# An interaction network on eight cores: SyncE stores tile 1, plain weights are loaded in place, all weight splitting goes into the head, and VectorE makes one quarter of h2

## The chip, the cores and the metric

One Trainium2 chip, all 8 cores, each with its own 256 rows of the batch of 2048 and no exchange between them. The metric is device microseconds of the slowest core. TensorE is called PE, VectorE DVE, ScalarE ACT, GpSimd POOL and SyncE SP below.

## The reference, cut to what matters

```python
e = jnp.stack([tbl_0[ids[:, 0]], ..., tbl_38[ids[:, 38]]], axis=1)      # 2048 x 39 x 16
h = x = e
for i in range(3):                        # W_i: (39 * Fk) x 128, Fk = 39, 64, 64
    out = relu(einsum('bfd,bgd,fgs->bsd', x, h, W_i.reshape(39, Fk, 128)) + b_i)
    if i != 2:
        h, direct = out[:, :64], out[:, 64:]
    else:
        direct = out
    outs.append(direct)
tower = concatenate(outs, axis=1).sum(-1)  # 2048 x 256
# then relu(concat(tower, dense) @ W_top1 + b), relu(. @ W_top2 + b), . @ W_top3
```

## The kernel before, in words

A core's 256 rows are cut into nine tiles, j = 0 to 8: 16 rows, seven times 32, 16 again. With the 16 embedding words of a row a full tile has 512 columns, the first and the last have 256. A product z of two fields, column by column, is made on DVE (`products`, L569), and PE contracts it with a chunk of 128 weight rows. Layer 0 has 7 chunks of 117 rows (`x_pairs`); layers 1 and 2 have 20 chunks of 128 rows each (`x_wide` times one of two banks, A for the first ten chunks, B for the others). A bank of 128 rows holds 32 outputs of the layer before, four times over: ACT makes it with four copies of 32x512 out of the accumulator (`finish`, L780), so that one h takes 2 x 4 copies and one more for the direct half (L770).

`PLAN` cuts each layer into units. A "full" unit is multiplied in plain float32 (L660). A "pool" or "own" unit is split: ACT rounds z to a high part (`round_z`, L759), POOL ("pool") or DVE ("own") makes the low part (`make_lo`, L371), and PE multiplies high by high, high by low (L649) and low by high (L637). For that the weights of the split chunks are also kept in two parts. In each tile the order on PE is layer 1 of tile j, layer 0 of tile j + 1, layer 2 of tile j. ACT's order is written out: the roundings of layer 1 and of layer 0, then the first five copies of h2 (`FINISHES_AT_ONCE`), then the roundings of layer 2 with the late copies between them (`LATE_FINISH`). DVE makes products of layer 1, of layer 0 of the next tile, the two sums of the tile before (L581), then the products of layer 2.

The input takes this way. POOL gathers embedding rows with indirect DMAs (L408): 5 for tile 0, 10 for a full tile, 5 for the last. The rows are stored to `x_rows` in DRAM (`store_fields`, L395), the first 20 fields are copied behind the last (`wrap_rows`, L399), and SP loads from there `x_base` (L450), `x_pairs` (L456, 6 DMAs, 1.6 MB) and `x_wide` (L462, 4 DMAs, 2.6 MB for a full tile). SP's program for j = 0 to 7 is: base and pairs of tile j + 1, wide of tile j + 1, then store, wait and wrap of tile j + 2. All of it goes through SP's one queue. Two things lie outside: tile 1 is stored and wrapped from ACT's queue (L836 to L841), and after the wrap of tile 2 SP loads the weights of the top layers (`load_top`, 7 DMAs, 1.1 MB).

W1 and W2 come in two DMAs of 1280 KB each into the staging tile `top`. ACT copies the chunks of full units to `w_full`, and rounds those of split units into `w_hi` (L794); DVE makes `w_lo` (L528). All of W1 and half of W2 is done in the head, the rest of W2 among the work of tile 0. In the head POOL issues the 25 gathers of tiles 0 to 2 in one row.

Of the kernel before, what the change touches and what calls it, by code (L numbers as in the profile page):

```python
# [34 lines left out]
P = 128  # L35
# [65 lines left out]
FINISHES = 2 * QUARTERS + 1  # L101
# [60 lines left out]
W2_FIRST_UNITS = [u for u, _, c1 in units(2) if 2 * c1 <= WIDE_CHUNKS + 2]  # L162
# [65 lines left out]
STORES = [len(store_parts(j)) + (0 if j else len(wrap_parts(j))) for j in range(TILES)]  # L228


def build(nc, t):
    with ExitStack() as ctx:
# [20 lines left out]
        b0 = sb("b0", [P, 1])  # L253
        b1 = sb("b1", [P, 1])
        b2 = sb("b2", [P, 1])
# [8 lines left out]
        def chunk_rows(words):  # L264
# [4 lines left out]
        assert 2 * WIDE_CHUNKS * P <= X_SLOTS * TILE and 2 * PAIR_CHUNKS * P <= Z_RING["pool"] * UNIT["pool"] * TILE  # L269
        w_raw = [chunk_rows(stage0[:, 0:PAIR_CHUNKS * P]),  # L270
                 chunk_rows(stage[:, 0:WIDE_CHUNKS * P]), chunk_rows(stage[:, WIDE_CHUNKS * P:2 * WIDE_CHUNKS * P])]
# [33 lines left out]
        w_full_made = [sem(f"w{l}_full_made") for l in range(3)]  # L305
# [12 lines left out]
        x_again_made = sem("x_again_made")  # L318
        out0 = sem("layer0_out")
# [54 lines left out]
        def wait_weights(eng, layers):  # L374

            for l in layers:
                eng.wait_ge(w_full_made[l], len(units(l)) - len(split_units(l)))
                eng.wait_ge(w_lo_made[l], len(split_units(l)))
# [23 lines left out]
        @block.gpsimd  # L402
        def _(pool):
            def gather(j, groups):

                for g in groups:
                    column = FIRST_GATHER[j] + g
                    pool.indirect_dma_start(  # L408
                        out=rows[:, j % AHEAD, g * DIM:(g + 1) * DIM], out_offset=None, in_=t["tables"],
                        in_offset=bass.IndirectOffsetOnAxis(ap=table_row[:, column:column + 1].bitcast(U32), axis=0),  # L410
                    ).then_inc(gathered[j % AHEAD] if j else first_gathered[g], 16)


            pool.wait_ge(ids_loaded, 16)
            nc.gpsimd.tensor_tensor(table_row[:, :], ids_and_starts[:, 0, :], ids_and_starts[:, 1, :], ALU.add
                                    ).then_inc(table_rows_made, 1)
            pool.wait_ge(table_rows_made, 1)
            for j in range(AHEAD):
                gather(j, range(GATHERS[j]))
            if EARLY_LO:  # L420
                pool.wait_ge(lo_made["pool"], EARLY_LO)

            for j in range(TILES):
                los = [(l, u) for l, u in ORDER if kind_of(l, u) == "pool" and not (l == 0 and j == LAST)]
                if j + AHEAD < TILES:
                    pool.wait_ge(x_stored[j % AHEAD], 16 * in_slot(j, STORES))
                for i, (layer, u) in enumerate(los):
                    if not lo_on_vector(j + (layer == 0), layer, u):
                        make_lo(pool, j + (layer == 0), layer, u)
                    if j + AHEAD < TILES:  # L430
                        gather(j + AHEAD, gathers_at(j + AHEAD, i))

        @block.sync
        def _(sp):
# [24 lines left out]
            def load_wide(j, t0, t1, done):  # L459

                for q in range(QUARTERS):
                    sp.dma_start(wide_of(j, t0, t1)[q * QUARTER:(q + 1) * QUARTER],  # L462
                                 window(j, q * X_SLOTS, [[0, QUARTER]], t0, t1)).then_inc(done, 16)
# [45 lines left out]
        def _(dve):  # L509
# [9 lines left out]
            def weights_lo(layer, first=0, end=None):  # L519

                r = slice(0, P if layer else PAIR_ROWS)
                for done, u in enumerate(split_units(layer)):
                    if u < first or (end is not None and u >= end):
                        continue
                    _, c0, c1 = units(layer)[u]
                    slots = weight_slots(layer, c0, c1)
                    dve.wait_ge(w_hi_made[layer], done + 1)
                    nc.vector.tensor_tensor(w_lo[layer][r, slots, :], w_raw[layer][r, c0:c1, :],  # L528
                                            w_hi[layer][r, slots, :].bitcast(F32), ALU.subtract
                                            ).then_inc(w_lo_made[layer], 1)  # L530

            weights_lo(0)
            weights_lo(1)
            weights_lo(2, end=len(W2_FIRST_UNITS))

            def products(j, layer, owed=None):
# [3 lines left out]
                for u, c0, c1 in units(p):  # L540
# [7 lines left out]
                    if layer and c0 in (0, X_SLOTS):  # L548
                        finished = 2 * QUARTERS if c0 else QUARTERS
                        dve.wait_ge(out0 if layer == 1 else out1, FINISHES * j + finished)  # L550
# [38 lines left out]
            def sum_layers01(j):  # L589
                dve.wait_ge(out0, FINISHES * (j + 1))  # L590
                dve.wait_ge(out1, FINISHES * (j + 1))
# [6 lines left out]
            for j in range(TILES):  # L598
# [3 lines left out]
                if j == 0:  # L602
                    weights_lo(2, first=len(W2_FIRST_UNITS))
# [7 lines left out]
                if owed:  # L611
                    make_lo(dve, *owed)
                owed = products(j, 2)
# [6 lines left out]
        def _(pe):  # L620
# [96 lines left out]
            for j in range(TILES):  # L717
                if j:
                    pe.wait_ge(out1, FINISHES * j)
# [5 lines left out]
                if j < LAST:  # L725
                    pe.wait_ge(out0, FINISHES * (j + 1))
# [8 lines left out]
                if j == LAST:  # L735
                    pe.wait_ge(out1, FINISHES * TILES)
# [7 lines left out]
        def _(act):  # L744
# [17 lines left out]
            def finish(j, layer, step):  # L762
# [3 lines left out]
                if step == 2 * QUARTERS:  # L766
                    if j >= 2:
# [3 lines left out]
                                         bias=bias[HALF:P, :]).then_inc(done, 1)  # L771
# [3 lines left out]
                if layer == 0 and step == QUARTERS and j:  # L775
                    wait_a_used(act, j - 1, 2)
                part, q = divmod(step, QUARTERS)
# [3 lines left out]
                                     bias=bias[src, :]).then_inc(done, 1)  # L781

            def finish2(j):
# [3 lines left out]
                nc.scalar.activation(direct2[:, 0:COLS[j]], acc2[:, 0:COLS[j]], ACT.Relu, bias=b2[:, :]).then_inc(out2, 1)  # L787

            def weight_hi(layer, u):

                _, c0, c1 = units(layer)[u]
                r = slice(0, P if layer else PAIR_ROWS)
                full = kind_of(layer, u) == "full"
                nc.scalar.activation((w_full if full else w_hi)[layer][r, weight_slots(layer, c0, c1), :],  # L794
                                     w_raw[layer][r, c0:c1, :], ACT.Copy
                                     ).then_inc((w_full_made if full else w_hi_made)[layer], 1)
# [22 lines left out]
            for l in (1, 2):  # L819
                act.dma_start(w_raw[l][:, :, :], t[f"W{l}"].rearrange("r (c s) -> r c s", s=P)).then_inc(w_loaded[l], 16)  # L820
            for b, src in ((b0, t["b0"]), (b1, t["b1"]), (b2, t["b2"])):
                act.dma_start(b[:, :], src.rearrange("(p o) -> p o", o=1)).then_inc(biases_loaded, 16)
            act.wait_ge(w0_added, 1)
            for u, _, _ in units(0):
                weight_hi(0, u)
# [7 lines left out]
            for u in W2_FIRST_UNITS:  # L833
                weight_hi(2, u)
            act.wait_ge(biases_loaded, 16 * 3)
# [8 lines left out]
            w2_owed = [u for u, _, _ in units(2) if u not in W2_FIRST_UNITS]  # L844
            for j in range(TILES):
                for i, u in enumerate(split_units(1)):
# [7 lines left out]
                    if w2_owed:  # L854
                        weight_hi(2, w2_owed.pop(0))
                while w2_owed:
                    weight_hi(2, w2_owed.pop(0))
# [75 lines left out]
```

## Time and profile before

| | |
|---|---|
| median of 3 runs | 378.77 us (375.97 to 379.69) |
| the profiled execution's span, slowest core | 376.4 us |
| spans of the eight cores | 367.1 to 376.4 us |
| busy share PE, DVE, ACT, POOL | 86%, 76%, 65%, 69% |
| moved by DMA | 42.89 MB, mean 114 GB/s |

The span runs from the first to the last instruction of a core. The profiled execution has no time of its own beside its span; the median of the runs stands 2.4 us above that span. "Busy" of PE is modelled, so its share says little of how near to its limit it works.

### The profile page before, as it was taken

The numbers are of one execution on the slowest core, as the hardware profiler recorded it, in microseconds if no ns is written. First come the engines' busy times: TensorE is split into PE (matmuls) and PEld (weight loads), VectorE is DVE, ScalarE is ACT, GpSimd is POOL, SyncE is SP. The second block draws the span as 40 slices with busy tenths as digits, with TensorE's granted clock in tenths as the row PEclk, the third lists the DMA queues.
The fourth block names the chain that finished last, engine by engine and source line by source line (L and its number), as shares of the span: only waits on it lengthen the run. The fifth ranks groups of instructions, "written<-read, shape, count | busy, mean of one in ns | idle before, by whom it ended". The sixth has DMA issues, their size and how long they took to land.

```text
span 376.4 us, 4946 instructions; the slowest of 8 cores (367.1 to 376.4 us)
## 1 busy us (share of the span) xinstructions
PE 323.0 (86%) x1201; PEld 216.7 (58%) x1201; DVE 284.8 (76%) x299; ACT 243.6 (65%) x368; POOL 259.9 (69%) x181
## 2 busy tenths in 40 slices
PE   0065198897499999999999999999999999699997
PEld 0043085654266665666665666666665567459686
DVE  0321298893699979998999898989998997887610
ACT  0620647952599469947985797689759973974821
POOL 4776057888099969997999799767865575555410
PEclk9985569999699999999999999999999999999996
DMA  6765599389939957874686749463923140000000
GB/s 183 207 114 102 134 182 199 45 221 176 192 42 183 218 91 172 178 146 81 141 175 118 136 79 209 83 165 72 215 47 105 51 90 2 0 1 3 0 0 2
DMA packets 22945, 42.89 MB, mean 114 GB/s; under 512 B 15445, under 2 KB 17710, under 8 KB 20818
## 3 DMA queue, kind: packets, MB, share of 16 engines
q1 hardware_dynamic: 17622, 38.33, 47.5%
q0 software_dynamic: 2560, 0.66, 3.5%
q10 hardware_dynamic: 2735, 3.58, 3.5%
q8 instruction: 11, 0.18, 0.2%
q14 instruction: 17, 0.14, 0.1%
HBM read 41.89 MB, written 0.97 MB: 114 GB/s over the span
## 4 chain that ended last, share of the span: by engine, by line
PE 61%; DMA 13%; ACT 9%; issue 7%; SPq 7%; DVE 2%; ACTq 0%; POOL 0%; DVEq 0%; POOLq 0%
PE bank L660 25%; PE bank L649 22%; PE bank L637 11%; DMA x_rows<-embedding_rows 6%; ACT bank L780 5%; DMA x_pairs<-x_rows 4%; ACT z_hi_pool L759 3%; SPq L456 3%; DMA embedding_rows<-in_tables,table_row 2%; SPq L462 2%; PE bank L696 2%; DVE z_pool L569 1%; SPq L450 1%; PE bank L683 1%; DMA ids_and_starts<-in_ids_and_starts 1%
## 5 line engine op out<-in xcount | busy, mean ns | idle before, releaser
L371 POOL TENSOR_TENSOR z_lo_pool<-z_pool,z_hi_pool 128x1024 fp32r<-128x1024 f32 (+4 forms) x96 | 182.1, 1904 | 68.4 <-ACT z_hi_pool L759 59.0
L660 PE MATMUL bank<-z_full,w_full 128*128 128x512 f32 (+6 forms) x318 | 134.0, 558 | 0.0
L759 ACT ACTIVATE z_hi_pool<-z_pool 128x1024 fp32r<-128x1024 f32 (+4 forms) x98 | 82.6, 859 | 55.9 <-DVE z_pool L569 53.7
L780 ACT ACTIVATE bank<-bank,b 32x512 f32<-32x512 f32 (+1 forms) x144 | 85.9, 597 | 35.7 <-remote 17.8
L569 DVE TENSOR_TENSOR z_pool<-x_wide,bank 128x1024 f32<-128x1024 f32 (+2 forms) x90 | 83.7, 954 | 18.9 <-ACT bank L780 18.8
L408 POOL DMA_INDIRECT embedding_rows<-in_tables,table_row x80 | 77.2, 965 | 29.7 <-DVE z_lo_pool L371 14.0
L660 PEld LDWEIGHTS bank<-z_full,w_full 128*128 128x128 f32 (+3 forms) x318 | 61.1, 194 | 46.4 <-issue 41.4
L649 PE MATMUL bank<-z_hi_pool,w_hi 128*128 128x512 f32 (+5 forms) x169 | 71.1, 425 | 8.1 <-ACT z_hi_pool L759 7.6
L569 DVE TENSOR_TENSOR z_full<-x_wide,bank 128x1536 f32<-128x1536 f32 (+5 forms) x45 | 70.7, 1570 | 0.7 <-PE bank L660 0.6
L649 PE MATMUL bank<-z_hi_pool,w_lo 128*128 128x512 f32 (+5 forms) x169 | 62.3, 373 | 0.0
L637 PE MATMUL bank<-z_lo_pool,w_hi 128*128 128x512 f32 (+5 forms) x169 | 60.9, 429 | 0.3 <-POOL z_lo_pool L371 0.3
L371 DVE TENSOR_TENSOR z_lo_own<-z_own,z_hi_own 128x1024 fp32r<-128x1024 f32 (+4 forms) x53 | 50.3, 950 | 10.5 <-ACT z_hi_own L759 9.7
L649 PE MATMUL bank<-z_hi_own,w_hi 128*128 128x512 f32 (+3 forms) x88 | 34.7, 397 | 17.7 <-ACT z_hi_own L759 17.6
L569 DVE TENSOR_TENSOR z_own<-x_wide,bank 128x1024 f32<-128x1024 f32 (+2 forms) x45 | 41.3, 917 | 11.1 <-ACT bank L780 9.3
L759 ACT ACTIVATE z_hi_own<-z_own 128x1024 fp32r<-128x1024 f32 (+4 forms) x53 | 42.5, 803 | 8.5 <-DVE z_own L569 7.3
L649 PEld LDWEIGHTS bank<-z_hi_pool,w_hi 128*128 128x128 f32 (+2 forms) x169 | 32.4, 192 | 25.1 <-issue 20.8
L637 PEld LDWEIGHTS bank<-z_lo_pool,w_hi 128*128 128x128 f32 (+2 forms) x169 | 31.4, 190 | 15.1 <-issue 10.8
L649 PEld LDWEIGHTS bank<-z_hi_pool,w_lo 128*128 128x128 f32 (+2 forms) x169 | 32.7, 193 | 7.8 <-issue 3.6
L649 PE MATMUL bank<-z_hi_own,w_lo 128*128 128x512 f32 (+3 forms) x88 | 33.1, 379 | 0.0
L649 PEld LDWEIGHTS bank<-z_hi_own,w_hi 128*128 128x128 f32 (+1 forms) x88 | 17.1, 195 | 25.8 <-issue 23.6
L637 PE MATMUL bank<-z_lo_own,w_hi 128*128 128x512 f32 (+3 forms) x88 | 26.9, 370 | 0.0
L569 DVE TENSOR_TENSOR z_full<-x_pairs,bank 117x1536 f32<-117x1536 f32 (+2 forms) x11 | 15.5, 1410 | 10.7 <-DMA x_pairs<-x_rows 4.5
(38 smaller groups left out, 159.8 us busy)
## 6 DMA issues: line engine op xcount, KB each, us to landing
x_wide<-x_rows SPq DMA_DIRECT2D x28, 640.0 KB
x_pairs<-x_rows SPq DMA_DIRECT2D x21, 390.0 KB
x_pairs<-x_rows SPq DMA_DIRECT2D x21, 156.0 KB
top<-in_W ACTq DMA_DIRECT2D x2, 1280.0 KB
x_base<-x_rows SPq DMA_DIRECT2D x21, 78.0 KB
embedding_rows<-in_tables,table_row POOLq DMA_INDIRECT x80
x_wide<-x_rows SPq DMA_DIRECT2D x4, 320.0 KB
x_pairs<-x_rows SPq DMA_DIRECT2D x6, 195.0 KB
```

The lines of the kernel that those rows point to most:

```text
L371: eng.tensor_tensor(lo[r], z_of(kind, n)[r, m, cols], hi[r].bitcast(F32), ALU.subtract).then_inc(lo_made[kind], 1)
L408: pool.indirect_dma_start(out=rows[:, j % AHEAD, g * DIM:(g + 1) * DIM], out_offset=None, in_=t["tables"], in_offset=bass.IndirectOffsetOn ...
L450: sp.dma_start(x_base[g * FIELDS:(g + 1) * FIELDS, 0:COLS[j]], dram(j, 0, [[COLS[j], FIELDS], [1, COLS[j]]])).then_inc(base_loaded, 16)
L456: sp.dma_start(chunks_of(x_pairs, j, c0, c1)[g * FIELDS:(g + 1) * FIELDS], window(j, shift(0, g), [[COLS[j], FIELDS]], c0, c1)).then_inc(d ...
L462: sp.dma_start(wide_of(j, t0, t1)[q * QUARTER:(q + 1) * QUARTER], window(j, q * X_SLOTS, [[0, QUARTER]], t0, t1)).then_inc(done, 16)
L569: nc.vector.tensor_tensor(out, fields, by, ALU.mult).then_inc(made[kind], 1)
L637: ins = nc.tensor.matmul(acc[:, cols], w_of[r, w, :], z[r, c - c0, :], start=False, stop=(final and c == c1 - 1))
L649: nc.tensor.matmul(acc[:, cols], part[layer][r, w, :], z_hi[kind][r, n % HI_RING[kind], c - c0, cols], start=(c == 0 and part is w_hi), st ...
L660: ins = nc.tensor.matmul(acc[:, cols], w_of, z_full[r, n % FULL_RING, c - c0, cols], start=(c == 0), stop=(final and c == c1 - 1))
L696: ins = nc.tensor.matmul(top2_bank[m][:, cols], wt2[:, k, m * P:(m + 1) * P], act1[:, k, cols], start=(k == 0), stop=(k == steps - 1))
L759: nc.scalar.activation(z_hi[kind][r, n % HI_RING[kind], m, 0:COLS[j]], z_of(kind, n)[r, m, 0:COLS[j]], ACT.Copy).then_inc(hi_made[kind], 1)
L780: nc.scalar.activation(h[q * QUARTER:(q + 1) * QUARTER, cols], acc[src, cols], ACT.Relu, bias=bias[src, :]).then_inc(done, 1)
```

## The change

- **h2's last quarter of bank A.** ACT makes three of the four copies of A (`A_COPIES[1]` = 3). DVE copies rows 0 to 31 of the bank to rows 96 to 127, once ACT's first copy is there, and waits for its own copy (`h2_copied`) before the first product of layer 2. `FINISHES_AT_ONCE` goes from 5 to 4 (three of A, one of B).
- **Weights.** The host puts the split chunks of W1 and W2 (13 and 12 of 20) ahead of the plain ones. Plain chunks are loaded by a DMA of their own straight into `w_full`; split chunks are rounded and subtracted in two pieces for each layer, all in the head. The three biases come in one DMA.
- **Tile 1** is stored and wrapped by SP, behind the twelve loads of `x_wide` of tile 0, and no longer by ACT.
- **Gathers.** Of tile 2's ten gathers only five are issued in the head; the other five are issued one behind each of POOL's first five places in tile 0, beside the gathers of tile 3 that are there already.
- **Top weights** are loaded at j = 2, behind the wrap of tile 4, and not at j = 0.

```diff
-FINISHES_AT_ONCE = QUARTERS + 1
-LATE_FINISH = ((("h2", 5),), (("h2", 6),), (("h2", 7),), (("h2", 8), ("h1", 0)),
+A_COPIES = (QUARTERS, QUARTERS - 1)
+FINISHES_AT_ONCE = QUARTERS
+LATE_FINISH = ((("h2", 4),), (("h2", 5),), (("h2", 6),), (("h2", 7), ("h1", 0)),
...
+HI_PIECES = {1: ((0, 5), (5, SPLIT_CHUNKS[1])), 2: ((0, SPLIT_CHUNKS[2] // 2), (SPLIT_CHUNKS[2] // 2, SPLIT_CHUNKS[2]))}
...
+EARLY_OF_TILE2 = GATHERS[2] // 2
...
-            for j in range(AHEAD):
-                gather(j, range(GATHERS[j]))
+            gather(0, range(GATHERS[0]))
+            gather(1, range(GATHERS[1]))
+            gather(2, range(EARLY_OF_TILE2))
...
+                late = list(range(EARLY_OF_TILE2, GATHERS[2])) if j == 0 else []
                 for i, (layer, u) in enumerate(los):
                     if not lo_on_vector(j + (layer == 0), layer, u):
                         make_lo(pool, j + (layer == 0), layer, u)
+                    if late:
+                        gather(2, [late.pop(0)])
...
+            store_fields(1)
+            wait_stored(1)
+            wrap_rows(sp, 1)
             for j in range(LAST):
                 wait_z_made(sp, j, 0)
-                if j == 0:
-                    wait_stored(1)
...
-                if j == 0:
+                if j == 2:
                     wait_weights(sp, (1, 2))
                     load_top()
...
-                if j == 0:
-                    weights_lo(2, first=len(W2_FIRST_UNITS))
...
+                dve.wait_ge(out1, FINISHES[1] * j + 1)
+                h2 = h_bank[h_place(j, H2_A)]
+                nc.vector.tensor_copy(h2[(QUARTERS - 1) * QUARTER:P, 0:COLS[j]], h2[0:QUARTER, 0:COLS[j]]
+                                      ).then_inc(h2_copied, 1)
                 owed = products(j, 2)
...
-            for l in (1, 2):
-                act.dma_start(w_raw[l][:, :, :], t[f"W{l}"].rearrange("r (c s) -> r c s", s=P)).then_inc(w_loaded[l], 16)
+            load_split_weights(act, 1)
+            load_plain_weights(act, 1)
+            load_split_weights(act, 2)
+            load_plain_weights(act, 2)
+            act.dma_start(biases[:, :], t["biases"]).then_inc(biases_loaded, 16)
             act.wait_ge(w0_added, 1)
...
+            act.wait_ge(w_loaded[1], 16)
+            wide_weights_hi(nc.scalar, 1, 0)
             for part in wrap_parts(0):
                 wait_first_gathers(act, part)
                 store_part(act, 0, part).then_inc(x_stored[0], 16)
-            act.wait_ge(w_loaded[1], 16)
-            for u, _, _ in units(1):
-                weight_hi(1, u)
+            wide_weights_hi(nc.scalar, 1, 1)
             act.wait_ge(w_loaded[2], 16)
...
-            act.wait_ge(gathered[1], 16 * GATHERS[1])
-            for part in store_parts(1):
-                store_part(act, 1, part).then_inc(x_stored[1], 16)
-            act.wait_ge(x_stored[1], 16 * STORES[1])
-            wrap_rows(act, 1)
-            for step in range(FINISHES):
+            for step in range(FINISHES[0]):
                 finish(0, 0, step)
```

## Rows read from the trace of the kernel before

**Rows 1.** The page: its head.

```profile
span 376.4 us, 4946 instructions; the slowest of 8 cores (367.1 to 376.4 us)
```

**Rows 2.** Spans and granted TensorE clock of the cores: one of the other die.

```profile
core 7: 373.5 us, clock 0.959
```

**Rows 3.** Chain that ended last, core 1, 171.9 to 181: start, us, what.

```profile
173.00 0.64 ACT bank L780
...
175.00 0.66 ACT bank L780
...
177.98 1.07 ACT z_hi_pool L759
```

**Rows 4.** Timeline of PE, core 1, where layer 2 begins.

```profile
178.07 0.40 PE L649 MATMUL bank<-z_hi_pool,w_hi 128*128 128x512 f32 x1
178.31 0.40 PE L649 MATMUL bank<-z_hi_pool,w_lo 128*128 128x512 f32 x1
179.19 0.47 PE L649 MATMUL bank<-z_hi_pool,w_hi 128*128 128x512 f32 x1 [0.48 <-ACT z_hi_pool L759]
```

**Rows 5.** Timeline of DVE, core 1, the same place.

```profile
173.00 1.27 DVE L581 TENSOR_REDUCE tower<-direct 128x32 f32<-128x512 f32 x2
175.82 1.82 DVE L569 TENSOR_TENSOR z_pool<-x_wide,bank 128x512 f32<-128x512 f32 x2 [1.54 <-ACT bank L780]
```

**Rows 6.** Busy time by engine, core 1, one period.

```profile
173.00:209.50 36.50, 36.02 (x125) 22.73 (x124) 34.11 (x33) 28.18 (x38) 32.62 (x22) 1.00 0.65 132
```

**Rows 7.** Timeline of DVE, core 1, layer 2 of the last tile.

```profile
349.85 1.02 DVE L569 TENSOR_TENSOR z_pool<-x_wide,bank 128x256 f32<-128x256 f32 x2 [4.29 <-ACT bank L780]
```

**Rows 8.** Timeline of DVE, core 7: the two waits for pairs.

```profile
55.46 1.23 DVE L569 TENSOR_TENSOR z_own<-x_pairs,bank 117x1024 f32<-117x1024 f32 x1 [2.89 <-DMA x_pairs<-x_rows]
...
92.34 1.23 DVE L569 TENSOR_TENSOR z_own<-x_pairs,bank 117x1024 f32<-117x1024 f32 x1 [6.02 <-DMA x_pairs<-x_rows]
```

**Rows 9.** Timeline of SP's DMA issues, core 7.

```profile
45.19 16.42 SPq L395 DMA_DIRECT2D x_rows<-embedding_rows  x2
68.54 0.57 SPq L399 DMA_DIRECT2D x_rows<-x_rows  x1
...
74.56 3.45 SPq L456 DMA_DIRECT2D x_pairs<-x_rows  x6
...
104.41 0.47 SPq L399 DMA_DIRECT2D x_rows<-x_rows  x1
...
108.15 2.61 SPq L456 DMA_DIRECT2D x_pairs<-x_rows  x6
```

**Rows 10.** Core 7, issue to landing: ACT's store, wide of tile 0, gathers 40-58, top.

```profile
DMA to landing us min/median/max: 4.4/4.7/5.0
...
DMA to landing us min/median/max: 5.9/6.5/8.0
...
DMA to landing us min/median/max: 10.7/11.2/13.1
...
DMA to landing us min/median/max: 5.3/5.9/6.1
```

**Rows 11.** Chain of core 7, 60 to 100: the store of tile 2.

```profile
45.79 22.69 DMA x_rows<-embedding_rows
```

**Rows 12.** Timeline of POOL, core 7, its first work of tile 0.

```profile
45.31 0.94 POOL L408 DMA_INDIRECT embedding_rows<-in_tables,table_row  x1 [9.29 <-DVE z_lo_pool L371]
47.41 1.30 POOL L371 TENSOR_TENSOR z_lo_pool<-z_pool,z_hi_pool 128x512 fp32r<-128x512 f32 x1 [1.16 <-ACT z_hi_pool L759]
```

**Rows 13.** Timelines of ACT and DVE, core 7: layer 0's end, W2's low parts.

```profile
37.00 3.62 ACT L780 ACTIVATE bank<-bank,b 32x256 f32<-32x256 f32 x8 [12.77 <-DMA x_rows<-embedding_rows]
...
49.82 1.62 DVE L528 TENSOR_TENSOR w_lo<-top,w_hi 128x256 fp32r<-128x256 f32 x3
```

**Rows 14.** SP's issues in a late tile, core 1: store, then wrap.

```profile
277.02 0.92 SPq L395 DMA_DIRECT2D x_rows<-embedding_rows  x2
279.07 0.47 SPq L399 DMA_DIRECT2D x_rows<-x_rows  x1
```

More of the change, by code:

```diff
@@ L160, with split_chunks_first @@
 FIRST_WIDE = list(zip([0] + FIRST_ENDS[:-1], FIRST_ENDS))
-W2_FIRST_UNITS = [u for u, _, c1 in units(2) if 2 * c1 <= WIDE_CHUNKS + 2]
+HI_PIECES = {1: ((0, 5), (5, SPLIT_CHUNKS[1])), 2: ((0, SPLIT_CHUNKS[2] // 2), (SPLIT_CHUNKS[2] // 2, SPLIT_CHUNKS[2]))}
+def split_chunks_first(layer):
+    plain = [c for u, c0, c1 in units(layer) for c in range(c0, c1) if kind_of(layer, u) == "full"]
+    return [c for c in range(CHUNKS[layer]) if c not in plain] + plain
 assert all(X_SLOTS in (c1 for _, _, c1 in units(l)) for l in (1, 2))
@@ L252, in build @@
         w_lo = [sb(f"w{l}_lo", [P, SPLIT_CHUNKS[l], P], F32R) for l in range(3)]
-        b0 = sb("b0", [P, 1])
-        b1 = sb("b1", [P, 1])
-        b2 = sb("b2", [P, 1])
+        biases = sb("biases", [P, 3])
+        b0, b1, b2 = (biases[:, l:l + 1] for l in range(3))
         bt1 = sb("bt1", [P, TOP1 // P])
@@ L268, in build @@
         stage0 = z_pool[:, :, :, :].rearrange("p r u n -> p (r u n)")
-        assert 2 * WIDE_CHUNKS * P <= X_SLOTS * TILE and 2 * PAIR_CHUNKS * P <= Z_RING["pool"] * UNIT["pool"] * TILE
+        assert sum(SPLIT_CHUNKS[1:]) * P <= X_SLOTS * TILE and 2 * PAIR_CHUNKS * P <= Z_RING["pool"] * UNIT["pool"] * TILE
         w_raw = [chunk_rows(stage0[:, 0:PAIR_CHUNKS * P]),
-                 chunk_rows(stage[:, 0:WIDE_CHUNKS * P]), chunk_rows(stage[:, WIDE_CHUNKS * P:2 * WIDE_CHUNKS * P])]
+                 chunk_rows(stage[:, 0:SPLIT_CHUNKS[1] * P]),
+                 chunk_rows(stage[:, SPLIT_CHUNKS[1] * P:(SPLIT_CHUNKS[1] + SPLIT_CHUNKS[2]) * P])]
         w0_mirror = chunk_rows(stage0[:, PAIR_CHUNKS * P:2 * PAIR_CHUNKS * P])
@@ L304, in build @@
         w_hi_made = [sem(f"w{l}_hi_made") for l in range(3)]
-        w_full_made = [sem(f"w{l}_full_made") for l in range(3)]
+        w0_full_made = sem("w0_full_made")
+        w_full_loaded = {l: sem(f"w{l}_full_loaded") for l in (1, 2)}
         w_lo_made = [sem(f"w{l}_lo_made") for l in range(3)]
@@ L457, in load_pairs, with load_wide @@
                                      window(j, shift(0, g), [[COLS[j], FIELDS]], c0, c1)).then_inc(done, 16)
-            def load_wide(j, t0, t1, done):
-                for q in range(QUARTERS):
+            def load_wide(j, t0, t1, done, quarters=range(QUARTERS)):
+                for q in quarters:
                     sp.dma_start(wide_of(j, t0, t1)[q * QUARTER:(q + 1) * QUARTER],
@@ L517, in _ @@
             dve.wait_ge(w0_added, 1)
[L519 to L534, printed above, removed]
+            for done, u in enumerate(split_units(0)):
+                _, c0, c1 = units(0)[u]
+                slots = weight_slots(0, c0, c1)
+                dve.wait_ge(w_hi_made[0], done + 1)
+                nc.vector.tensor_tensor(w_lo[0][r, slots, :], w_raw[0][r, c0:c1, :],
+                                        w_hi[0][r, slots, :].bitcast(F32), ALU.subtract).then_inc(w_lo_made[0], 1)
+            for layer in (1, 2):
+                for piece in range(len(HI_PIECES[layer])):
+                    wide_weights_lo(nc.vector, layer, piece)
             def products(j, layer, owed=None):
@@ L765, in finish @@
                 cols = slice(0, COLS[j])
-                if step == 2 * QUARTERS:
+                copies_a = A_COPIES[layer]
+                if step == copies_a + QUARTERS:
                     if j >= 2:
@@ L774, in finish @@
                     wait_accumulated(act, j, layer)
-                if layer == 0 and step == QUARTERS and j:
+                if layer == 0 and step == copies_a and j:
                     wait_a_used(act, j - 1, 2)
-                part, q = divmod(step, QUARTERS)
+                part, q = (0, step) if step < copies_a else (1, step - copies_a)
                 h = h_bank[h_place(j, ((H1_A, H1_B), (H2_A, H2_B))[layer][part])]
@@ L786, in finish2, with first_weight_hi @@
                     act.wait_ge(sums[1], j)
[L787 to L796, printed above, removed]
+                nc.scalar.activation(direct2[:, 0:COLS[j]], acc2[:, 0:COLS[j]], ACT.Relu, bias=b2).then_inc(out2, 1)
+            def first_weight_hi(u):
+                _, c0, c1 = units(0)[u]
+                r = slice(0, PAIR_ROWS)
+                full = kind_of(0, u) == "full"
+                nc.scalar.activation((w_full if full else w_hi)[0][r, weight_slots(0, c0, c1), :],
+                                     w_raw[0][r, c0:c1, :], ACT.Copy
+                                     ).then_inc(w0_full_made if full else w_hi_made[0], 1)
             def top1_relu(part):
```

68 lines of the change are left out of this document (41 added, 27 removed).

## The prediction

> **What bounds the kernel now.** I read the head of the page first: the slowest core's span is 376.4 us [rows 1]. The page gives no other time of that execution, and the median of the runs, 378.77, stands 2.4 us above it. I take differences from the trace and put them on the median. Then I read the chain that ended last, and after it the engines' timelines where the chain changes engine.
>
> From about 100 us to 340 us the kernel runs with a fixed period. In the stretch from 173 to 209.5 PE is busy 36.02 us of 36.5, DVE 34.11 and ACT 28.18 [rows 6], so PE is full but for one gap. The gap is where layer 2 begins. PE ends the first unit with matmuls that start 0.24 us apart (178.07, 178.31), and the next starts at 179.19, 0.88 us later [rows 4]: about 0.65 us is lost, for the high part of the second unit. The chain shows what that waited for [rows 3]: ACT makes the four copies of h2's bank A from 173.00 to 175.66, DVE's first product of layer 2 starts at 175.82, ACT rounds the second unit from 177.98 on. DVE stood idle for 1.54 us before that product [rows 5]. This pattern stands six times in the chain, from 136.5 to 318.9 us, always with the same four copies.
>
> The stage before 100 us has another bound. Core 7, of the other die, has a span of 373.5 us [rows 2]. Its DVE waits twice for `x_pairs`: 2.89 us for tile 1 and 6.02 us for tile 2 [rows 8]. What leads to the second wait is SP's queue: the store of tile 2, issued from 45.19 on, lands 22.69 us later, behind wide of tile 1; then come wrap at 68.54, the seven top loads, base, and pairs only at 74.56 [rows 9, 11].
>
> **h2's quarter on DVE.** One copy of 32x512 leaves ACT's run ahead of the first product; the copies of [rows 3] start 0.67 us apart (173.00 to 175.00 is three of them). DVE's added copy waits for ACT's first, done at 173.64, and stands behind DVE's two sums, which end at 174.27 [rows 5]; nothing but the products of layer 2 is queued behind it. The trace has no copy on DVE from bank to bank. The nearest rows are ACT's copy of the same shape, 0.64 us [rows 3], and the two sums with a pass over 512 columns each, 1.27 together [rows 5]; so 0.6 to 1.3. I take 0.65, the row with the same shape. Then it ends at 174.9, ACT's third copy at 175.0, and the product starts at 175.16. A copy of 1.3 would end at 175.6 and leave 0.1 of the 0.66. DVE's own load grows from 34.1 to 34.8 of a period of 35.8, which still fits. Everything that ACT and DVE do after it moves up by 0.66, and PE's gap of 0.65 goes; what is late next is PE itself, which then works without a gap. So 6 x 0.65 = 3.9 us. In the last tile the copies have 256 columns, and DVE waits 4.29 us for them [rows 7]; the top layers run beside it, but the chain goes through ACT there too: 0.4 us more. Sum: 4.3, bounds 0.6 (6 x 0.1) and 5.0 (tile 1 too, if it no longer waits for its input).
>
> **Weights.** DVE loses 1.62 us of low parts within tile 0 [rows 13] and ACT some roundings; both then wait for pairs of tile 1 anyway [rows 8], so this gives nothing by itself. In the head they stand in time that both engines spend waiting for `x_rows`. If the first piece of W1 landed late, ACT's store of the wrapped rows of tile 0 would be behind it: 0 to 1 us, I take 0. The biases are nothing.
>
> **ACT freed of tile 1's store.** ACT waits 12.77 us before the copies of layer 0 and starts them at 37.00 [rows 13], held by the store's landing and not by PE. How long PE had been done no row shows; I put it at 1 us at most, and it is hidden by the same wait for pairs.
>
> **SP stores tile 1.** The store now stands behind wide of tile 0 in SP's queue, and SP waits for it before base and pairs of tile 1. From ACT it landed in 4.4 to 5.0 us, while wide took 5.9 to 8.0 [rows 10]: behind wide it is 0 to 3.6 us later. I take 1, since most of wide had been moved when the rows were there. Pairs of tile 1 and all behind them on SP shift by that. The Trainium skill, DMA: Bandwidth & Descriptors, section on queues, rings and completion order, says that a DMA engine takes turns between the queues it has work for, and drains one queue in order. This speaks against the move, as the store loses its turn beside wide. The trace bears it out in size: 22.69 us for a store behind a full wide in the same queue [rows 11].
>
> **Five late gathers.** POOL reached its first work of tile 0 at 45.31 with one gather of 0.94 [rows 12]. Now three gathers stand ahead of the first low part and two between each of the next. Starting at 44.3 (that 1 us sooner), with 1.1 us for a gather and 1.3 for a low part or less [rows 12], the last gather of tile 2 is issued at about 56.5. POOL's own delay of some 3 us is hidden by the wait for pairs of tile 1. But gathers issued in this stretch took 10.7 to 13.1 us to land [rows 10], so these are there at 67.2 to 69.6, and only then can SP issue the store. Before, that store was already in the queue and landed at 68.5. In a late tile store and landing take 2.05 us (277.02 to 279.07) [rows 14]; beside other traffic ACT's took 4.4 to 5.0, and there are two to issue. So the rows are there at 69.3 to 75.2, 0.8 to 6.7 later than 68.5. If the gathers land sooner, the store goes in behind wide and loses nothing. Bounds 0 and 6.7; I take 3, which holds the 1 us of the paragraph before in it.
>
> **Top loads moved.** From wrap to the first pair takes 6.02 us for tile 2 and 3.74 for tile 3 (104.41 to 108.15) [rows 9]: 2.3 to 6.0 saved, and I take 2.5. Their 1.1 MB also leave the DMA engines; they landed in 5.3 to 6.1 us [rows 10], mostly before pairs were issued, so 0 to 3 us of pairs' transfer, I take 1. At j = 2 the loads stand ahead of base and pairs of tile 4, which have over 20 us until they are used; that costs nothing, and up to 5 if that cover were gone.
>
> **The sum.** Pairs of tile 2 land 3 - 2.5 - 1 = 0.5 us earlier, which counts fully while DVE waits for them. With the 4.3 of h2: 4.8 us. 378.8 - 4.8 = 374.0.
>
> **Rivals.**
> *The head gains too.* If wide of tile 1, not the gathers, still sets when the store lands, the 3 us fall away: 4.3 + 3.5 + 0.6 for tile 1 = 8.4, 370.4 us. For it: the store took 22.69 us because of that queue. Against it: the gathers' landing times.
> *The late gathers hold the input.* At the upper bounds the store of tile 2 lands 6.7 us later, SP saves the least, 2.3, and bytes nothing: +4.4 in the head. With wide of tile 1 late by 3.6 as well, and store and gathers both behind it, +8. Against the 4.3 of h2 this ends at +0.1 to +3.7, 378.9 to 382.5; I price it at 380. It decides from a landing of the store at 68.5 + 3.5 + 4.3 = 76.3 us on. The rule on turns of queues named above gives this case its first part: by it the store of tile 1 costs up to the 3.6 us.
> *h2's copy brings nothing*, because DVE's copy takes 1.3 us or waits behind the sums: 0.6 + 0.5 = 1.1, 377.7 us. For it: DVE has the higher load. Against: it stands idle at this very place in each period.
>
> **How the numbers follow.** Forecast 374.0, chance 0.54; head gains too 370.4, 0.21; late gathers 380, 0.13; no gain from the copy 377.7, 0.12. One per cent is 3.8 us, which is about what a measurement of this kernel can tell from no change. The forecast's own spread, 371.5 to 376.5, lies on both sides of 375.0: two thirds of it count as faster. So faster 0.36 + 0.21 + 0.01 = 0.58, slower 0.08, same 0.34. The range leaves out the ends of the first two rivals: 368.5 to 379.5.
>
> **What the profile would show.** In each period DVE's copy with about 0.65 us, the product 0.16 us behind ACT's third copy, PE without a gap at the start of layer 2, and a period of 35.8 in place of 36.5. In the head the store of tile 2 issued by SP at 67 us or later, not 45; pairs of tile 2 issued 3 to 4 us behind the wrap; DVE's wait for them 5 to 6.5 us on core 7. I would be wrong if PE's gap moved to another place in the period, or if the head shifted by more than 3 us either way.

## The result and the profile after

| | before | after |
|---|---|---|
| median of the runs, slowest core | 379.23 us (375.97 to 381.32, 4 runs) | 366.55 us (364.64 to 367.72, 4 runs) |
| profiled execution: span of the slowest core | 376.4 us | 365.0 us |

The ratio is 0.968, 95% interval 0.962 to 0.974: about 12.2 us less, where 4.8 were forecast. The direction was right, the size was not. A second set of runs of the same kernel gave 365.83 us and 0.965 (0.960 to 0.970). Ratios, and the mean spans further down, leave out the runs in which the cores of one die were slower than the other's at a lower clock; medians are of all runs.

The head of the page after, answering to [rows 1]:

```profile
span 365.0 us, 4925 instructions; the slowest of 8 cores (357.1 to 365.0 us)
```

**From 100 us on it went as forecast.** DVE, core 1, where layer 2 begins (timeline: start, us, engine, line, operation, tiles, idle before and what ended it), answering to [rows 5]:

```profile
164.22 1.27 DVE L620 TENSOR_REDUCE tower<-direct 128x32 f32<-128x512 f32 x2
165.53 0.70 DVE L652 COPY bank<-bank 32x512 f32<-32x512 f32 x1
166.41 1.82 DVE L608 TENSOR_TENSOR z_pool<-x_wide,bank 128x512 f32<-128x512 f32 x2 [0.18 <-DVE bank L652]
```

The copy takes 0.70 us; the product starts 0.18 us behind it, and DVE's 1.54 us of idling are gone. PE at the same place, answering to [rows 4]:

```profile
169.27 0.40 PE L690 MATMUL bank<-z_hi_pool,w_hi 128*128 128x512 f32 x1
169.50 0.40 PE L690 MATMUL bank<-z_hi_pool,w_lo 128*128 128x512 f32 x1
169.78 0.47 PE L690 MATMUL bank<-z_hi_pool,w_hi 128*128 128x512 f32 x1
```

The second unit starts 0.28 us behind the first and not 0.88. Busy time of the engines (PE, PEld, DVE, ACT, POOL, then granted clock, DMA share, GB/s), core 1, one period, answering to [rows 6]:

```profile
136.50:172.30 35.80, 35.80 (x124) 22.75 (x123) 34.75 (x34) 27.43 (x37) 32.24 (x22) 1.00 0.83 180
```

PE is busy 35.80 of 35.80 us, and DVE's load has grown by 0.64.

**The rest came out of the head.** SP's issues on core 7, answering to [rows 9]:

```profile
30.80 1.04 SPq L434 DMA_DIRECT2D x_rows<-embedding_rows  x2
34.83 0.57 SPq L438 DMA_DIRECT2D x_rows<-x_rows  x1
...
37.09 2.64 SPq L499 DMA_DIRECT2D x_pairs<-x_rows  x6
...
63.22 1.02 SPq L434 DMA_DIRECT2D x_rows<-embedding_rows  x2
66.05 0.47 SPq L438 DMA_DIRECT2D x_rows<-x_rows  x1
66.62 1.46 SPq L493 DMA_DIRECT2D x_base<-x_rows  x3
68.29 2.62 SPq L499 DMA_DIRECT2D x_pairs<-x_rows  x6
```

The store of tile 2 is now issued at 63.22 us and not at 45.19, but it takes 1.02 us and not 16.42, and its wrap follows at 66.05, 2.5 us sooner than before. From the wrap to the first pair it is 2.24 us instead of 6.02. DVE, core 7, answering to [rows 8]:

```profile
50.00 1.23 DVE L608 TENSOR_TENSOR z_own<-x_pairs,bank 117x1024 f32<-117x1024 f32 x1 [1.02 <-DMA x_pairs<-x_rows]
...
83.04 1.23 DVE L608 TENSOR_TENSOR z_own<-x_pairs,bank 117x1024 f32<-117x1024 f32 x1 [0.32 <-DMA x_pairs<-x_rows]
```

Tile 2's product starts 9.3 us earlier on this core, with a wait of 0.32 us where 5 to 6.5 were forecast; on the other seven the wait is 0 to 3.4 us. Over the eight cores the product starts at 91.5 us before and 84.9 after (means), so 6.6 us come from the head. Of these the wrap is 0.5 earlier, the step from wrap to first pair 3.7 shorter (6.2 to 2.5), and the step from first pair to product 2.4 shorter (17.1 to 14.7). From the product to the end it is 280.5 us before and 276.3 after (means): 4.2. The prediction had named a shift of the head by more than 3 us as a sign that it is wrong.

### The profile page after: what moved, and what is told of

It reads as the page before. It is cut to its first block, busy times and chain, and to the rows that moved or that the text cites. A ratio compares the mean times of both kernels' runs of the same rounds, so it can differ in the third digit from the quotient of the medians.

```text
span 365.0 us, 4925 instructions; the slowest of 8 cores (357.1 to 365.0 us)
## 1 busy us (share of the span) xinstructions
PE 322.3 (88%) x1201; PEld 216.5 (59%) x1201; DVE 288.3 (79%) x297; ACT 235.3 (64%) x343; POOL 260.0 (71%) x181
## 4 chain that ended last, share of the span: by engine, by line
PE 62%; issue 13%; DMA 8%; SPq 5%; ACT 4%; DVE 4%; POOL 3%; DVEq 0%; ACTq 0%; POOLq 0%
PE bank L701 25%; PE bank L690 22%; PE bank L678 11%; DMA x_pairs<-x_rows 4%; PE bank L724 3%; ACT z_hi_pool L800 2%; SPq L505 2%; DMA embedding_rows<-in_tables,table_row 2%; SPq L499 2%; DVE z_pool L608 2%; DMA x_rows<-x_rows 2%; POOL z_lo_pool L384 1%; PE bank L737 1%; ACT bank L822 1%; POOL embedding_rows L447 1%
## 5 line engine op out<-in xcount | busy, mean ns | idle before, releaser
L822 ACT ACTIVATE bank<-bank,biases 32x512 f32<-32x512 f32 (+1 forms) x135 | 80.5, 597 | 28.9 <-PE bank L678 13.6
L447 POOL DMA_INDIRECT embedding_rows<-in_tables,table_row x80 | 77.6, 970 | 28.9 <-DVE z_lo_pool L384 13.1
L690 PE MATMUL bank<-z_hi_pool,w_hi 128*128 128x512 f32 (+5 forms) x169 | 73.3, 438 | 4.7 <-ACT z_hi_pool L800 4.6
L690 PE MATMUL bank<-z_hi_pool,w_lo 128*128 128x512 f32 (+5 forms) x169 | 64.1, 383 | 0.0
L690 PEld LDWEIGHTS bank<-z_hi_pool,w_lo 128*128 128x128 f32 (+2 forms) x169 | 33.5, 198 | 8.2 <-issue 3.9
```

Source lines behind the costliest of these rows:

```text
L447: pool.indirect_dma_start(out=rows[:, j % AHEAD, g * DIM:(g + 1) * DIM], out_offset=None, in_=t["tables"], in_offset=bass.IndirectOffsetOn ...
L690: nc.tensor.matmul(acc[:, cols], part[layer][r, w, :], z_hi[kind][r, n % HI_RING[kind], c - c0, cols], start=(c == 0 and part is w_hi), st ...
L822: nc.scalar.activation(h[q * QUARTER:(q + 1) * QUARTER, cols], acc[src, cols], ACT.Relu, bias=bias[src]).then_inc(done, 1)
```

## The experiments

Sixteen kernels, each timed beside the kernel before. The slowest core of eight is a noisy measure, so the table has a second one: the span averaged over all eight cores and all runs compared, with the standard error of that row alone. By it the kernel before is at 371.4 (30 runs), the changed kernel at 360.4 (9 runs): 11.0 us less. Where a kernel starts from the changed one, "against" means 360.4; where it starts from the kernel before, 371.4.

These standard errors are too small for a comparison between sets of runs, which ran at different times and on different chips: the changed kernel itself gave 361.0 in its first set and 359.9 in the second, and the kernel before gave 371.1 to 371.8 in four. So a difference of 1 us or less in the last column is not shown.

| kernel | ratio to before (95%) | mean span | against its base |
|---|---|---|---|
| changed kernel again | 0.965 (0.960 to 0.970) | 359.9 ± 0.1 | |
| top loads back at j = 0 | 0.987 (0.981 to 0.993) | 367.3 ± 0.3 | +6.9 |
| ten gathers in the head | 0.962 (0.955 to 0.969) | 359.7 ± 0.2 | -0.7 |
| ACT stores tile 1 | 0.963 (0.959 to 0.968) | 361.1 ± 0.3 | +0.8 |
| both of these | 0.966 (0.962 to 0.971) | 359.8 ± 0.3 | -0.6 |
| h2 by ACT alone | 0.983 (0.978 to 0.989) | 365.6 ± 0.3 | +5.2 |
| old weights | 0.971 (0.964 to 0.978) | 362.3 ± 0.3 | +1.9 |
| seven tiny loads early | 0.968 (0.960 to 0.976) | 362.4 ± 0.1 | +2.0 |
| two large loads early | 0.983 (0.975 to 0.991) | 365.5 ± 0.6 | +5.1 |
| three word loads early | 0.965 (0.960 to 0.970) | 361.4 ± 0.3 | +1.0 |
| top loads ahead of tile 2's store | 0.982 (0.977 to 0.987) | 364.7 ± 0.4 | +4.3 |
| no wrap for tiles 1 and 2 | 0.967 (0.964 to 0.971) | 360.2 ± 0.2 | -0.2 |
| the same, ten gathers in the head | 0.968 (0.965 to 0.972) | 359.2 ± 0.2 | -1.2 |
| before, top loads at j = 2 | 0.983 (0.977 to 0.989) | 366.1 ± 0.3 | -5.3 |
| before, h2's copy | 0.994 (0.988 to 0.999) | 368.1 ± 0.3 | -3.3 |
| before, new weights | 0.991 (0.987 to 0.995) | 369.5 ± 0.2 | -2.0 |

### Putting parts back, one at a time

The base again. 

> The changed kernel once more, as the base for the three that each take one part out of it. Every theory expects what it gave before: a ratio to the kernel before of about 0.968, and the second product of tile 2's layer 0 starting 6 to 9 us earlier than before on every core.

**Top loads.**

```diff
-                if j == 2:
+                if j == 0:
                     wait_weights(sp, (1, 2))
                     load_top()
```

> The changed kernel with the seven top loads back behind tile 2's wrap, at j = 0. By the prediction's price the loads cost 2.5 us of issue and 1 of bytes: 3.5 us over the changed kernel, pairs of tile 2 issued 5 to 6 us behind the wrap in place of 2.24. Rival, the top loads were the whole surplus of the head: 7 to 8 us over it, nearly back at the old starts of tile 2. Rival, DVE no longer waits for tile 2's pairs for long (0.3 us on core 7 in the changed kernel), so there is slack elsewhere and it costs 2 us or less on the cores whose wait is short.

7.8 us by the medians (373.66 against 365.83), 6.9 by the mean spans. SP on core 1:

```profile
66.69 0.47 SPq L438 DMA_DIRECT2D x_rows<-x_rows  x1
67.42 0.40 SPq L516 DMA_DIRECT2D wt<-in_Wt  x1
67.87 1.01 SPq L516 DMA_DIRECT2D bt<-in_bt  x2
68.93 0.47 SPq L517 DMA_DIRECT2D top<-in_Wt  x1
69.44 0.48 SPq L518 DMA_DIRECT2D top<-in_Wt  x1
69.97 0.49 SPq L519 DMA_DIRECT2D top<-in_Wt  x1
70.50 0.98 SPq L520 DMA_DIRECT2D top<-in_dense  x1
71.59 1.60 SPq L493 DMA_DIRECT2D x_base<-x_rows  x3
73.32 3.00 SPq L499 DMA_DIRECT2D x_pairs<-x_rows  x6
```

DVE on the same core:

```profile
91.86 1.23 DVE L608 TENSOR_TENSOR z_own<-x_pairs,bank 117x1024 f32<-117x1024 f32 x1 [7.96 <-DMA x_pairs<-x_rows]
```

Pairs are issued 6.63 us behind the wrap, and the product starts 18.54 us behind the first of them. In the run of the changed kernel beside it these are 2.12 and 14.80. Over the eight cores: wrap to pairs 6.5 against 2.3, pairs to product 16.7 against 14.6. So issue costs 4.2 us and the transfer 2.2; the wrap itself was 0.7 earlier in this profile, and tile 2's product starts 5.6 later.

**Gathers and tile 1's store.**

```diff
-EARLY_OF_TILE2 = GATHERS[2] // 2
+EARLY_OF_TILE2 = GATHERS[2]
```

> The changed kernel with all ten gathers of tile 2 in the head. The prediction's term: late gathers cost 3 us, so this should be 3 us faster than the changed kernel, with tile 2's store back in the queue behind wide and landing at about 62 instead of 66. Rival, the late gathers are what emptied the queues in the head: then the store and wrap of tile 1 and the first landings of tile 0 come later again, and this is 3 to 5 us slower than the changed kernel.

Tile 1's store leaves SP's place behind wide of tile 0 and goes to ACT, ahead of its copies out of layer 0:

```diff
-            store_fields(1)
-            wait_stored(1)
-            wrap_rows(sp, 1)
+            act.wait_ge(gathered[1], 16 * GATHERS[1])
+            for part in store_parts(1):
+                store_part(act, 1, part).then_inc(x_stored[1], 16)
+            act.wait_ge(x_stored[1], 16 * STORES[1])
+            wrap_rows(act, 1)
```

> The changed kernel with tile 1's store and wrap on ACT again, before it finishes layer 0 of tile 0. By the prediction the move to SP costs 1 us and ACT's 1 us is hidden, so this is the same or 1 us faster. Rival, ACT stood in wait_ge for the store while layer 0 of tile 0 was already there to finish, and everything of tile 0's layer 1 was held: then this is 2 to 5 us slower, with ACT's first copy out of layer 0 at 37 to 41 us in place of 34.7.

Both together:

> The changed kernel with both the ten gathers in the head and tile 1's store on ACT, each of which cost nothing when put back alone. If both terms of the prediction are nothing, this is the changed kernel's time within 1 us. Rival, each covers for the other: with both back ACT starts its copies of tile 0 at 35 to 42 us again, as in the four kernels that have both, and this is 2 to 4 us slower.

None of the three moves the time by more than 0.8 us in the table. Late gathers do cost something locally: with all ten in the head the wrap of tile 2 comes at 65.7 us (mean of the cores) instead of 67.4. But there DVE no longer waits for pairs of tile 2 (mean wait 0.1 us), so the product starts only 0.9 us sooner (83.4 instead of 84.3); the rest meets DVE's own work, as core 1 shows:

```profile
80.82 1.21 DVE L608 TENSOR_TENSOR z_pool<-x_pairs,bank 117x1024 f32<-117x1024 f32 x1
81.95 1.22 DVE L608 TENSOR_TENSOR z_own<-x_pairs,bank 117x1024 f32<-117x1024 f32 x1
```

**h2.** The table A_COPIES back at 4 and 4, DVE's copy and its wait gone.

> The changed kernel with all four copies on ACT: 4.3 us over the changed kernel, about 370, PE's gap of 0.65 us back at each start of layer 2. Rival: the weights and the head carry more than their share, and this costs 2 us or less.

5.2 us. On core 1 a stretch of 36.5 us holds the old work again, with PE's gap in it:

```profile
173.00:209.50 36.50, 36.01 (x125) 22.81 (x124) 34.10 (x32) 28.18 (x38) 32.91 (x22) 1.00 0.78 161
```

**Weights.** The kernel before with every part of the change but this one.

> The changed kernel with weights and biases as before: whole W1 and W2 loaded, unit by unit copied and rounded by ACT, the last low parts made by DVE within tile 0, three bias loads. The weights alone gave 3.5 us on the kernel before, so one theory expects 3 to 4 us over the changed kernel. Rival, the prediction's: DVE waits 2 to 6 us for tile 1's pairs in the changed kernel, which hides all of it: the same time.

1.9 us by the mean spans. (The 3.5 us in this expectation were the difference of two medians; the mean spans of the same runs, next section, give 2.0.) The slowest core's ratio, 0.971, is 0.003 to 0.006 above the two of the changed kernel, which its interval does not tell from nothing.

### Parts alone on the kernel before

> The kernel before with one edit: the top loads go to j = 2. Putting them back early cost the changed kernel 7.8 us, so the theory that they alone were the head's surplus expects 6 to 8 us less than before (0.979 to 0.984), with pairs of tile 2 issued 2.2 us behind the wrap. Rival: in the kernel before tile 2's store still waits behind the wide loads of tile 1, and the gain comes only together with another of the edits: 3.5 us or less, the price of the prediction.

> The kernel before with DVE's copy of h2's last quarter and nothing else: the forecast's term, 4.3 us less (0.989), all of it from 100 us on. Rival: with a late input for tile 2 or PE at a lower clock the copy gives 1 us or nothing.

> The changed kernel with top loads, gathers, tile 1's store and h2's copies all as before: the new weights and biases alone. The prediction: no change, 1.000 of before. Rival: the wait for tile 1's pairs does not hide them all (the stretch from tile 1's first pairs to the need of tile 2's was 2 us shorter in the changed kernel), and they give 1 to 2 us.

5.3, 3.3 and 2.0 us: together 10.6 of the 11.0, which leaves 0.4 for gathers and store. Against the kernel before as timed in their own set the three give 5.7, 3.7 and 2.3, and the whole change 11.4 in its second set, so what is left is nothing that these runs can tell from zero. Top loads and h2 cost more when put back (6.9 and 5.2) than they gave alone, so the parts do not add exactly.

The profiles separate h2 from the head, at one execution each. From the start of tile 2's product to the end of the span (mean of the eight cores) it takes 275.5 to 277.6 us in the fourteen profiles with DVE's copy, and 279.8 to 281.0 in the four without: 4.0 us between the two averages, whatever the head does.

### What of the top loads costs

```diff
+                if j == 0:
+                    wait_weights(sp, (1, 2))
+                    for i in range(7):
+                        sp.dma_start(wt1_dense[i:i + 1, :], t["Wt1"][2 * P + i:2 * P + i + 1, :]).then_inc(rows_tried, 16)
```

> The changed kernel, plus seven tiny loads (one row of 2 KB each) where the seven top loads stood before the change; the real ones stay at j = 2. Only the issue time is back. Theory: SP's issue of seven loads takes about 4 us (0.4 to 0.5 each by the trace of the kernel with the loads early), and with 0 to 2 us of slack at tile 2's pairs this costs 2.5 to 4 us of the 7.8. Rival: the issue is hidden, as the queue in front of the pairs is full anyway, and this costs nothing.

In the next two, load_top is cut in two parts and one of them goes to j = 0: wt1 and wt2, or wt3, bt1 and bt2.

> The changed kernel with only the two large top loads early (1.05 MB, two issues, 1 us), the five others at j = 2. Theory of bytes: tile 2's pairs stand behind a megabyte in the same queue at the 140 to 210 GB/s that the head moves, 5 to 7 us, less the slack: 4 to 6 us of the 7.8. The prediction's price for bytes and two issues: 1.7 us.

> The changed kernel with only the three loads of single words early (1,024 packets of 4 bytes, three issues, 1.4 us), the four others at j = 2. If the small packets cost what large ones cost, they are the surplus: 3 us or more. Otherwise only their issue counts, less the slack: 0 to 1.4 us.

| means of 8 cores, us | wrap to pairs | pairs to product |
|---|---|---|
| changed kernel | 2.3 | 14.6 |
| seven tiny loads | 4.8 | 15.1 |
| two large loads | 3.5 | 17.7 |
| three word loads | 3.7 | 15.8 |
| all seven | 6.5 | 16.7 |

The large loads are most of it: 1.05 MB lengthen the transfer by 3.1 us and SP's part by 1.2, and the spans by 5.1 (from three runs). The words and the mere issues cost 1 to 2 us of span. The three rows are not parts of a sum: the seven tiny loads hold the issues of all seven, so those of the large ones and of the words are in two rows, and 8.1 us in place of 6.9 is no surprise.

**Does the place matter?**

```diff
+                if j == 0:
+                    wait_weights(sp, (1, 2))
+                    load_top()
                 if j + 2 < TILES:
                     store_fields(j + 2)
```

> The changed kernel with the top loads at j = 0 again, but ahead of tile 2's store and not behind its wrap: right behind the wide loads of tile 1, where SP then waits for the late gathers anyway. The DMA engines of the changed kernel are at 0.17 to 0.48 of their time from 60 to 68 us. If what costs is that pairs of tile 2 stand behind a megabyte, most of the 7.8 us goes and this is 0 to 2 us over the changed kernel. Rival, any byte ahead of tile 2's input costs its time wherever it stands: 5 us or more over it.

4.3 us: 2.6 less than behind the wrap, far from nothing. SP on core 7:

```profile
45.02 9.31 SPq L517 DMA_DIRECT2D top<-in_Wt  x1
54.37 0.47 SPq L518 DMA_DIRECT2D top<-in_Wt  x1
54.89 9.41 SPq L519 DMA_DIRECT2D top<-in_Wt  x1
64.34 1.50 SPq L520 DMA_DIRECT2D top<-in_dense  x1
67.01 1.08 SPq L434 DMA_DIRECT2D x_rows<-embedding_rows  x2
71.53 0.47 SPq L438 DMA_DIRECT2D x_rows<-x_rows  x1
```

I had taken the idle stretch behind 60 us for free. Two of SP's issues take over 9 us here, but SP is done with the top loads at 65.84 and then stands idle until 67.01; on every core there are 1.2 to 1.8 us between them and the store. What the store waits for there are the late gathers. From issue to landing, core 7, in the changed kernel and here:

```profile
DMA to landing us min/median/max: 9.2/11.2/12.1
...
DMA to landing us min/median/max: 13.4/14.4/15.5
```

And the DMA engines (share and GB/s are the last two columns) from 60 to 66 us, in the same order:

```profile
60.00:66.00 6.00, 6.00 (x38) 5.27 (x37) 4.56 (x7) 5.44 (x11) 5.49 (x6) 1.00 0.24 27
...
60.00:66.00 6.00, 6.00 (x34) 4.89 (x33) 3.81 (x7) 5.41 (x11) 5.63 (x6) 0.99 0.99 154
```

So the megabyte fills the stretch in which the gathers land. Over the eight cores the store is issued 12.8 us behind the last gather of tile 2 and not 11.5, at 65.5 us instead of 64.5 (second set); the wrap follows it after 4.4 us instead of 2.9, and tile 2's product starts 3.1 us later.

### The serial step that is left

```diff
                     store_part(sp, j, part).then_inc(x_stored[j % AHEAD], 16)
+                if 0 < j < WRAPPED_FROM:
+                    for part in wrap_parts(j):
+                        store_part(sp, j, part).then_inc(x_stored[j % AHEAD], 16)
```

WRAPPED_FROM is 3, and the wraps of tiles 1 and 2 go.

> The changed kernel, but the wrapped rows of tiles 1 and 2 are stored straight from embedding_rows by SP, with the other two parts of the store, and the copy from DRAM to DRAM is left for tiles 3 on. In the head a wrap costs 2.1 us from its issue to the first pair (34.3 to 36.4, and 66.1 to 68.3), a third store 0.5. DVE waits 2 to 6 us for pairs of tile 1 and 0 to 3 for those of tile 2, so 1.5 us earlier there: 1 to 2 us less than the changed kernel. Rival: the DMA engines are full from 36 us on and pairs land no sooner, or 640 small packets slow the store: no change.

> The same with all ten gathers of tile 2 in the head. With them DVE did not wait for pairs of tile 2 at all, so only tile 1 is left to gain: 1 to 2 us below the changed kernel, at best 2 us below the run with the gathers alone.

No gain that the slowest core shows (366.69 and 366.39 us); the second is 1.2 us lower in the mean span, about as much as the changed kernel's two sets differ. Pairs of tile 2 were issued 1.1 us earlier than in the changed kernel's run (68.7 against 69.7), and took 15.1 us to the product instead of 14.6. Neither is shown to be faster than the changed kernel.

## Why the prediction missed

**"Top loads moved": 2.5 us of issue and 1 of bytes.** This is the largest miss: 3.5 us taken, 5.3 (alone) to 6.9 (put back) measured. Both terms were short. The issue I took as the difference of two intervals from wrap to pairs, 6.02 and 3.74 [rows 9]. The rows in between, which I left aside, had the answer. SP on core 7 of the kernel before, tiles 2 and 3:

```profile
69.38 0.40 SPq L473 DMA_DIRECT2D wt<-in_Wt  x1
...
72.44 0.52 SPq L477 DMA_DIRECT2D top<-in_dense  x1
73.07 1.38 SPq L450 DMA_DIRECT2D x_base<-x_rows  x3
...
104.98 1.47 SPq L450 DMA_DIRECT2D x_base<-x_rows  x3
```

For tile 2, base starts 4.5 us behind the wrap, for tile 3 0.6: the loads take 4.0 us. Tile 3's longer interval lies behind base, which ends at 106.45, 1.7 us ahead of the first pair. The bytes I let fall to 1 us because the loads landed in 5.3 to 6.1 us [rows 10], "mostly before pairs were issued". What counted was the rate. While pairs move, the DMA engines are full. Core 1 of the changed kernel's second run, before and while the pairs land (the last two columns are the DMA share and GB/s):

```profile
60.00:68.00 8.00, 7.81 (x50) 6.84 (x49) 6.90 (x10) 7.70 (x14) 7.45 (x7) 1.00 0.22 32
...
72.00:83.00 11.00, 11.00 (x39) 6.74 (x37) 9.42 (x9) 5.41 (x8) 10.49 (x8) 1.00 1.03 195
```

The same stretch with the top loads back:

```profile
72.00:76.00 4.00, 4.00 (x15) 2.25 (x13) 3.88 (x5) 1.69 (x4) 3.86 (x3) 1.00 0.95 268
76.00:92.00 16.00, 10.47 (x37) 6.52 (x35) 5.79 (x6) 3.73 (x5) 11.49 (x9) 0.96 1.02 202
```

At 195 GB/s the 1.1 MB are 5.6 us, at the 268 of the first stretch 4.1. Of these 2.2 to 3.1 us appeared as longer transfer; that the rest moved under SP's issues is an inference. The Trainium skill, DMA: Bandwidth & Descriptors, section Bandwidth, says that with both cores of an HBM domain streaming each gets about 358 GB/s. The trace does not reach that where pairs and wide land: 195 to 202 GB/s with the engines full.

**"Five late gathers": the store of tile 2 lands 3 us later.** It landed earlier: SP issued the store at 63.22, not at 67 or later, and the wrap came 2.5 us earlier on core 7 and 0.5 on the mean of the cores. That the gathers hold the store was right, but the price was not. POOL issued the last of the five at 53.98 us, not at 56.5:

```profile
53.98 0.95 POOL L447 DMA_INDIRECT embedding_rows<-in_tables,table_row  x1 [0.16 <-issue]
```

It started 1.4 us sooner than I took (42.95, not 44.3), and the low parts in between were shorter. On core 7 the last gather had landed after 9.2 us, by SP's store at 63.22; but that is the best of the eight cores, whose mean is 11.4 (9.2 to 14.1), inside the 10.7 to 13.1 of [rows 10]. The mean store is issued at 64.9 us. The other error is the place it was compared with: with all ten gathers in the head the wrap comes at 65.7, and not at the 68.5 of the kernel before, since the rest of the change had moved that too. The local price of late gathers is 1.7 us (wrap at 67.4 against 65.7), of which 0.9 reaches the product, and in the end no cost is shown: both parts put back give -0.6 us.

**"Weights": nothing.** Measured were 2.0 us alone and 1.9 put back. The step that failed is "both then wait for pairs of tile 1 anyway": it was read on core 7, where DVE waits 2.89 us [rows 8]. On cores 0 to 3 of the same trace that wait is 0 to 0.6 us. DVE on core 1, the slowest:

```profile
53.85 2.26 DVE L528 TENSOR_TENSOR w_lo<-top,w_hi 128x256 fp32r<-128x256 f32 x3
56.03 1.21 DVE L569 TENSOR_TENSOR z_pool<-x_pairs,bank 117x1024 f32<-117x1024 f32 x1
57.54 1.23 DVE L569 TENSOR_TENSOR z_own<-x_pairs,bank 117x1024 f32<-117x1024 f32 x1 [0.29 <-DMA x_pairs<-x_rows]
```

Here the 2.26 us of low parts stand in the way of the products. With the new weights alone the second product of tile 1 starts at 53.1 us (mean of 8 cores), against 54.6 to 55.7 in the three profiles with the old weights and the old head. In the changed kernel it is less clear. With the old weights put back DVE comes to these pairs at 49.7 us instead of 48.2, but it waits for them on all cores in both kernels, and they arrive later too: the product starts at 54.0, against 51.5 to 52.3 in the eight profiles that have the new weights and the same head up to there. What in the weights delays the pairs there is not settled.

**"SP stores tile 1": 1 us taken; "ACT freed": hidden.** Put back, +0.8 us, and with the ten gathers in the head -0.6: no cost of the move is shown. With the store back on ACT its first copy of tile 0 starts at 34.9 us and not 33.6 (means of 8 cores), so the "1 us at most" was about right. The rule on queues that take turns, held against it with up to 3.6 us, decided nothing. SP issued the store at 30.80, and the wrap followed 4.0 us later, no more than the 4.4 to 5.0 of ACT's store [rows 10].

**"h2's quarter on DVE": 4.3 us.** Right in mechanism and size: 3.3 alone, 5.2 put back, 4.0 by the profiles behind tile 2's product; 0.70 us for the copy, 0.6 of PE's 0.65 us gap gone, a period of 35.9 us in three of four (36.2 in one), by the starts of DVE's two sums on core 1, against 36.3 to 37.7 before. In the last tile the wait of 4.29 us [rows 7] mostly changed its place:

```profile
338.49 0.43 DVE L652 COPY bank<-bank 32x256 f32<-32x256 f32 x1 [3.21 <-ACT bank L822]
339.54 1.02 DVE L608 TENSOR_TENSOR z_pool<-x_wide,bank 128x256 f32<-128x256 f32 x2 [0.61 <-ACT bank L822]
```

**The sum.** Forecast 4.3 + 3.5 - 3 = 4.8. Measured by mean spans, each part alone, 3.3 + 5.3 + 2.0, and 0.4 for the rest: 11.0. So the top loads were short by 1.8 to 3.4 us, the gathers charged with about 3 that they did not cost, the weights short by 2. The rival "the head gains too", at 370.4, had the right direction and a chance of 0.21; it too lacked the larger top term and the weights. The slowest core gained more than the average, as the cores lie closer together: on average the slowest is 5.7 us above the mean of the eight before and 4.0 after.

## What to carry to other kernels

Price a load that stands ahead of a needed one twice: its issues, counted one by one, and its bytes at the rate of a stretch where the DMA engines are full; a short landing time in a quiet stretch says little. A quiet stretch is not free either when what ends it, here the landing of gathers from another queue, has to pass through the same DMA engines. Look at all cores, not only one: a wait that hides work on core 7 was absent on the slowest core, and a landing time of one core was the best of eight. Their mean span told apart effects of about 2 us that the slowest core could not; for less, the sets of runs differ too much.

## What the runs showed of the hardware

- DVE copied 32x512 words from one accumulator (PSUM) bank to another in 0.70 us and 32x256 in 0.43; ACT takes 0.64 for 32x512 [rows 3].
- A DMA issue of the top loads takes SP 0.4 to 0.5 us behind tile 2's wrap. Right behind the wide loads of tile 1 two of the seven take 7.9 to 10.5 us each (eight cores); the two of the store in [rows 9] took 16.42 together.
- Three loads of 1,024 single words (4 KB) took 1.0 us less of mean span than seven loads of one 2 KB row each, in the same set of runs (361.4 against 362.4).
- ACT's first copy of tile 0 starts at 39.4 to 42.3 us on two to four cores of one die in each of the seven profiles with all ten gathers of tile 2 in the head, and at 32.7 to 37.8 on the other cores. In the eleven with five late gathers it starts at 31.5 to 36.8 on every core. The row of a late core, both parts put back:

```profile
41.69 2.71 ACT L821 ACTIVATE bank<-bank,biases 32x256 f32<-32x256 f32 x6 [19.37 <-remote]
```

The trace names no release on the core itself, and the cause is open. With late gathers it is absent, yet the times of kernels with and without them are the same, so no price for it is shown.
